# Expert rows added in memory to three tables by token, in place of six rows a token stored apart

### Which function is being tuned?

```python
scores = sigmoid(x_flat @ w_gate)                    # 2048 tokens, 64 experts
_, topk_idx = top_k(scores, 6)                       # six experts a token
w = take_along_axis(scores, topk_idx); w = w / w.sum(-1)
pos = place of (token, k) in its expert's queue      # valid while pos < CAP = 128
x_disp = zeros((64, 128, 256)).at[flat_e, pos].set(x_flat[token_ids], mode='drop')
g, v = split(einsum('ecd,edh->ech', x_disp, w_up))
out_r = einsum('ech,ehd->ecd', silu(g) * v, w_down)
y_ts = where(valid, out_r[flat_e, pos_c], 0.0)
routed = (y_ts.reshape(N, 6, C) * w[:, :, None]).sum(axis=1)
x = layernorm(x + shared + routed)                   # shared: an expert that every token passes
```

### Which lines change?

Each scatter adds its rows to one of three tables with one row for every token, taken in turn by the expert's number; a scatter waits until the one before it on its table has landed. The row sent with a token carries one integer destination, the token's number, in place of six, and the table of slots is zeroed with a destination out of bounds. The combine reads three rows a token: TensorE adds the first, the shared expert's output and the residual; GpSimd adds the other two.

```diff
-RW = D + 20
+RW = D + 15
+SUMS = 3
...
-        routed = nc.dram_tensor("routed", (TOK * TOPK, D), F32, kind="Internal").ap()
+        routed = [nc.dram_tensor(f"routed{n}", (TOK, D), F32, kind="Internal").ap() for n in range(SUMS)]
...
+        def added(eng, experts):
+            for n in range(SUMS):
+                eng.wait_ge(s_sum[n], 16 * len(range(n, experts, SUMS)))
...
 # SyncE: zeroing, the groups' loads, the read-back
-            sp.dma_start(routed.rearrange("(p r) w -> p r w", p=P),
-                         zero[:, 0:D].unsqueeze(1).broadcast_to([P, TOK * TOPK // P, D])).then_inc(s_zero, 16)
+            for table in routed:
+                sp.dma_start(table.rearrange("(p r) w -> p r w", p=P),
+                             zero[:, 0:D].unsqueeze(1).broadcast_to([P, TOK // P, D])).then_inc(s_zero, 16)
...
-                    sp.wait_ge(s_gy[(j - XBUF) % YBUF], 16 * EPT * ((j - XBUF) // YBUF + 1))
+                    added(sp, (j - XBUF + 1) * EPT)
...
-                rows = routed[b * L * TOPK:(b + 1) * L * TOPK, :].rearrange("(t p k) d -> p t (k d)", p=P, k=TOPK)
-                sp.dma_start(back[:, b % KBUF, :, :], rows).then_inc(s_back[b % KBUF], 16)
+                for n, table in enumerate(routed):
+                    rows = table[b * L:(b + 1) * L, :].rearrange("(t p) d -> p t d", p=P)
+                    sp.dma_start(back[:, b % KBUF, n, :, :], rows).then_inc(s_back[b % KBUF], 16)
...
 # TensorE: the combine
             for b in range(NB):
-                pe.wait_ge(s_back[b % KBUF], 16 * (b // KBUF + 1))
+                sums = halves(bank[b % 4])
+                if b >= 4:
+                    pe.wait_ge(S["e_sum"], b - 3)
                 for t in range(LT):
                     n = b * LT + t
-                    if n >= 4:
-                        pe.wait_ge(S["e_sum"], n - 3)
-                    sums = bank[n % 4][:, 0:D]
-                    mm(sums, hshared[:, n * P:(n + 1) * P], wex[0:HS, ET, 2 * D:3 * D], start=True, stop=False)
-                    for k in range(TOPK // 2):
-                        last = mm(sums, ident, back[:, b % KBUF, t, k * D:(k + 1) * D], start=False,
-                                  stop=k == TOPK // 2 - 1)
-                    last.then_inc(S["e_pe"], 1)
+                    mm(sums[:, t, :], hshared[:, n * P:(n + 1) * P], wex[0:HS, ET, 2 * D:3 * D], start=True, stop=False)
+                    mm(sums[:, t, :], ident, xtok[:, n, :], start=False, stop=False)
+                    if t == 0:
+                        pe.wait_ge(s_back[b % KBUF], 16 * SUMS * (b // KBUF + 1))
+                    last = mm(sums[:, t, :], ident, back[:, b % KBUF, 0, t, :], start=False, stop=True)
+                last.then_inc(S["e_pe"], 1)
...
 # VectorE: a group's gates, and the combine
-                V.tensor_tensor(both[:, j, :, :, :], row[:, :, GATE:RW].rearrange("p e (q k) -> p e q k", q=2),
-                                mine[:, j, :, :].unsqueeze(2).broadcast_to([P, EPT, 2, TOPK]), ALU.mult)\
+                V.tensor_tensor(mine[:, j, :, :], mine[:, j, :, :], row[:, :, GATE:GATE + TOPK], ALU.mult)\
                     .then_inc(S["g_mt"], 1)
...
-                for t in range(LT):
-                    n = b * LT + t
-                    dve.wait_ge(S["e_pe"], n + 1)
-                    V.tensor_tensor(lnE_in[:, b % 2, t, :], bank[n % 4][:, 0:D], xtok[:, n, :], ALU.add)\
-                        .then_inc(S["e_sum"], 1)
-                dve.wait_ge(S["e_sum"], (b + 1) * LT)
+                at(dve, "e_pe", b, 1, 1)
                 at(dve, "e_half", b, 1, 1)
-                V.tensor_tensor(lnE_in[:, b % 2, :, :], lnE_in[:, b % 2, :, :], half[:, b % 2, :, :], ALU.add)\
-                    .then_inc(S["e_acc"], 1)
-                at(dve, "e_acc", b, 1, 1)
+                V.tensor_tensor(lnE_in[:, b % 2, :, :], halves(bank[b % 4]), half[:, b % 2, :, :], ALU.add)\
+                    .then_inc(S["e_sum"], 1)
+                at(dve, "e_sum", b, 1, 1)
...
 # GpSimd: the scatters, and the combine
                 for i in range(EPT):
+                    n = j * EPT + i
+                    if n >= SUMS:
+                        pool.wait_ge(s_sum[n % SUMS], 16 * (n // SUMS))
+                    where = gx[:, j % XBUF, i, DEST:DEST + 1].bitcast(U32)
                     Gp.indirect_dma_start(
-                        out=routed, out_offset=bass.IndirectOffsetOnAxis(ap=where[:, j, i:i + 1], axis=0),
-                        in_=gy[:, j % YBUF, i, :], in_offset=None, bounds_check=TOK * TOPK - 1, oob_is_err=False)\
-                        .then_inc(s_gy[j % YBUF], 16)
+                        out=routed[n % SUMS], out_offset=bass.IndirectOffsetOnAxis(ap=where, axis=0),
+                        in_=gy[:, j % YBUF, i, :], in_offset=None, bounds_check=TOK - 1, oob_is_err=False,
+                        compute_op=ALU.add).then_inc(s_sum[n % SUMS], 16)
...
-                k = TOPK // 2
-                rows = [back[:, b % KBUF, :, n * D:(n + 1) * D] for n in range(k, TOPK)]
-                Gp.tensor_tensor(out=half[:, b % 2, :, :], in0=rows[0], in1=rows[1], op=ALU.add)\
-                    .then_inc(S["e_p"], 1)
-                at(pool, "e_p", b, 1, 1)
-                Gp.tensor_tensor(out=half[:, b % 2, :, :], in0=half[:, b % 2, :, :], in1=rows[2], op=ALU.add)\
-                    .then_inc(S["e_half"], 1)
+                Gp.tensor_tensor(out=half[:, b % 2, :, :], in0=back[:, b % KBUF, 1, :, :], in1=back[:, b % KBUF, 2, :, :],
+                                 op=ALU.add).then_inc(S["e_half"], 1)
```

More of the change, by code:

```diff
@@ L97, in mixed_kernel @@
         slots = keep_sb("slots", [P, LT, 8], U32)
-        dests_both = keep_sb("dests", [P, 2, LT, TOPK])
-        dests, dests_step = dests_both[:, 0, :, :], dests_both[:, 1, :, :]
+        dests_both = keep_sb("dests", [P, 2, LT], I32)
+        dests, dests_step = dests_both[:, 0, :], dests_both[:, 1, :]
         own = keep_sb("own", [P, E])
@@ L150, in mixed_kernel @@
         bout = send[:, 0, 0:D]
-        slot_int, own_int, dest_int = x3s[:, 0, 0:E].bitcast(I32), x3s[:, 0, E:2 * E].bitcast(I32), \
-            x3s[:, 1, 0:LT * TOPK].bitcast(I32)
+        slot_int, own_int = x3s[:, 0, 0:E].bitcast(I32), x3s[:, 0, E:2 * E].bitcast(I32)
         wqv_sb = sb("wqv_sb", [P, DT, QV])
@@ L211, in mixed_kernel @@
         mine = d_sb("mine", [P, ET, EPT, TOPK])
[L212 to L215, removed]
+        gates = d_sb("gates", [P, ET, EPT])
+        back = wex[:, 0:KBUF * LT, :].rearrange("p (n t) (k d) -> p n k t d", n=KBUF, k=SUMS)
         half = d_sb("half", [P, 2, LT, D])
@@ L232, in mixed_kernel @@
         s_gx = [sem(f"s_gx{n}") for n in range(XBUF)]
-        s_gy = [sem(f"s_gy{n}") for n in range(YBUF)]
+        s_sum = [sem(f"s_sum{n}") for n in range(SUMS)]
         s_back = [sem(f"s_back{n}") for n in range(KBUF)]
@@ L251, in mixed_kernel @@
                    g_mt h_up h_th h_v h_g h_h g_tr g_xa g_xb g_up g_th g_g g_h g_dn g_ya g_yb
-                   e_pe e_half e_p e_sum e_acc e_st e_var e_pow e_rstd e_ln""".split()
+                   e_pe e_half e_sum e_st e_var e_pow e_rstd e_ln""".split()
         S = {n: sem(n) for n in names}
@@ L378, in _ @@
                 if j >= XBUF:
-                    sp.wait_ge(s_gy[(j - XBUF) % YBUF], 16 * EPT * ((j - XBUF) // YBUF + 1))
+                    added(sp, (j - XBUF + 1) * EPT)
                 rows = xdisp[j * EPT * CAP:(j + 1) * EPT * CAP, :].rearrange("(e p) w -> p e w", p=P)
                 sp.dma_start(gx[:, j % XBUF, :, :], rows).then_inc(s_gx[j % XBUF], 16)
-            for n in range(YBUF):
-                sp.wait_ge(s_gy[n], 16 * EPT * len(range(n, GROUPS, YBUF)))
+            added(sp, E)
             for b in range(NB):
                 if b >= KBUF:
-                    at(sp, "e_pe", b - KBUF, LT, LT)
+                    at(sp, "e_pe", b - KBUF, 1, 1)
                     at(sp, "e_half", b - KBUF, 1, 1)
-                rows = routed[b * L * TOPK:(b + 1) * L * TOPK, :].rearrange("(t p k) d -> p t (k d)", p=P, k=TOPK)
-                sp.dma_start(back[:, b % KBUF, :, :], rows).then_inc(s_back[b % KBUF], 16)
+                for n, table in enumerate(routed):
+                    rows = table[b * L:(b + 1) * L, :].rearrange("(t p) d -> p t d", p=P)
+                    sp.dma_start(back[:, b % KBUF, n, :, :], rows).then_inc(s_back[b % KBUF], 16)
             for n in range(2):
@@ L515, in r_copies @@
                 sent_before(act, b)
-                act.wait_ge(s_zero, 32)
+                act.wait_ge(s_zero, 16 * (1 + SUMS))
                 nc.scalar.activation(send[:, :, 0:D], lnC[:, :, :], ACT.Copy).then_inc(S["c_copy"], 1)
@@ L561, in g_rows @@
                 act.wait_ge(S["g_dn"], j + 1)
-                act.wait_ge(S["g_mt"], 4 * j + 4)
+                act.wait_ge(S["g_mt"], 3 * j + 3)
                 if j >= YBUF:
-                    act.wait_ge(s_gy[j % YBUF], 16 * EPT * (j // YBUF))
+                    added(act, (j - YBUF + 1) * EPT)
```

(57 more changed lines are left out.)

### What does the profiler show before the change?

One profiled execution on the slowest core, in us unless ns is written; L12 is line 12 of the kernel. 1 busy time (PEld: TensorE's weight loads), 2 busy tenths in 40 slices (PEclk: granted clock), 3 DMA queues, 4 the chain that ended last, 5 costly groups with the idle time before them and its releaser, 6 DMA issues.

```text
span 779.9 us, 10797 instructions
## 1 busy us (share of the span) xinstructions
PE 581.7 (75%) x3542; PEld 432.0 (55%) x3542; DVE 463.6 (59%) x1399; ACT 244.1 (31%) x487; POOL 340.7 (44%) x396
## 2 busy tenths in 40 slices
PE   3647889999998998998998988962770347572394
PEld 1435668678677677677677677541440135451262
DVE  3756747659679679679579575151351326452086
ACT  1213304535444444344354323310430113331000
POOL 2707013024027337337328348038016427777475
PEclk9769989999999999999999996885685569877597
DMA  9999900000000100100101101027000055762792
GB/s 350 348 267 359 333 0 1 1 1 1 2 0 30 59 1 36 51 0 36 50 0 41 37 0 56 4 98 285 0 7 11 4 177 151 219 218 99 282 417 89
DMA packets 45877, 80.35 MB, mean 103 GB/s; under 512 B 4326, under 2 KB 35890, under 8 KB 45328
## 3 DMA queue, kind: packets, MB, share of 16 engines
q1 hardware_dynamic: 35008, 57.40, 22.2%
q0 software_dynamic: 7680, 17.22, 6.2%
q10 hardware_dynamic: 3152, 5.26, 1.8%
HBM read 38.93 MB, written 45.68 MB: 108 GB/s over the span
## 4 chain that ended last, share of the span: by engine, by line
PE 39%; DVE 27%; issue 11%; DMA 9%; POOL 9%; ACT 4%; DVEq 1%; POOLq 0%; ACTq 0%
PE ps L711 7%; PE ps L767 5%; PE ps L778 5%; PE ps L700 4%; DMA mix_gx<-xdisp 3%; POOL xdisp L1467 3%; PE ps L628 3%; DMA routed<-mix_gy,mix_where 3%; DVE uc L1006 2%; DVE lnC_in L1239 2%; POOL routed L1484 2%; PE ps L673 2%; DVE KT L1133 2%; PE ps L789 2%; PE ps L736 2%
## 5 line engine op out<-in xcount | busy, mean ns | idle before, releaser
L1467 POOL DMA_INDIRECT xdisp<-send,slots x96 | 99.3, 1034 | 30.8 <-issue 30.8
L486 ACT ACTIVATE store_c<-ps 128x1024 f32<-128x1024 f32 x64 | 62.1, 1022 | 63.8 <-PE ps L767 63.7
L1484 POOL DMA_INDIRECT routed<-mix_gy,mix_where x64 | 62.3, 973 | 33.6 <-issue 17.1
L1409 POOL TENSOR_TENSOR rstdA<-mvA,ln_eps 128x2 f32<-128x2 f32 x8 | 1.5, 193 | 158.6 <-DVE mvA L989 158.6
L700 PE MATMUL ps<-x1hi,w13hi 128*128 128x256 f32 x256 | 62.2, 326 | 9.2 <-DVE hT L1081 9.2
L711 PE MATMUL ps<-w_sb,hT 128*128 128x256 f32 x256 | 62.5, 395 | 2.2 <-DVE hT L1081 2.2
L1434 POOL TENSOR_TENSOR rs<-rs,mhalf 128x20 f32<-128x20 f32 x16 | 58.6, 3675 | 0.6
L711 PEld LDWEIGHTS ps<-w_sb,hT 128*128 128x128 f32 x256 | 48.1, 195 | 15.7 <-issue 7.2
L628 PE MATMUL ps<-xT,win 128*128 128x256 f32 (+1 forms) x192 | 53.1, 425 | 2.8 <-ACT uc L422 1.7
L700 PE MATMUL ps<-x1lo,w13hi 128*128 128x256 f32 x256 | 53.9, 293 | 0.0
L700 PE MATMUL ps<-x1hi,w13lo 128*128 128x256 f32 x256 | 53.7, 293 | 0.0
(11 more groups left out here) (221 smaller groups left out, 1307.1 us busy)
## 6 DMA issues: line engine op xcount, KB each, us to landing
routed<-send SPq DMA_DIRECT2D x1, 12288.0 KB, 88.1
mix_wex<-routed SPq DMA_DIRECT2D x8, 1536.0 KB, 10.4
xdisp<-send SPq DMA_DIRECT2D x1, 8832.0 KB, 56.0
mix_gx<-xdisp SPq DMA_DIRECT2D x16, 552.0 KB, 4.3
mix_wex<-in_wexp SPq DMA_DIRECT2D x1, 6144.0 KB, 21.6
xtok<-in_x SPq DMA_DIRECT2D x1, 2048.0 KB, 18.0
w13raw<-in_w SPq DMA_DIRECT2D x2, 1024.0 KB, 21.0
out<-mix_lnE ACTq DMA_DIRECT2D x8, 256.0 KB, 2.2
```

What stands on the lines that cost most here:

```text
L486: nc.scalar.activation(prob[n % 2][:, 2 * p:2 * p + 2, :], ps[:, 3 + 2 * p:5 + 2 * p, :], ACT.Exp)\
L1467: Gp.indirect_dma_start(out=xdisp, out_offset=bass.IndirectOffsetOnAxis(ap=slots[:, t, k:k + 1], axis=0), in_=send[:, t, :], in_offset=Non ...
L1484: Gp.indirect_dma_start(out=routed, out_offset=bass.IndirectOffsetOnAxis(ap=where[:, j, i:i + 1], axis=0), in_=gy[:, j % YBUF, i, :], in_o ...
```

### How long did it take before?

| | |
|---|---|
| time, median of 3 runs (lowest to highest) | 778.53 us (778.09 to 781.79) |
| the profiled execution's own time, its span | 781.72 us, 779.9 us |
| mean granted TensorE clock | 0.863 of full speed |
| busy: PE, DVE, POOL, ACT | 581.7, 463.6, 340.7, 244.1 us |
| POOL scatter into `routed` (L1484) | 64, 62.3 us busy, 973 ns each |
| POOL scatter into `xdisp` (L1467) | 96, 99.3 us busy, 1034 ns each |
| reading `routed` back (L390) | 8 transfers of 1536 KB, median 10.4 us to landing |
| zeroing `routed` (L370) | one transfer of 12,288 KB, 88.1 us to landing |
| 632.0 to 644.6 us: PE, DVE, ACT, POOL busy | 9.18, 6.60, 3.67, 0.00 us |
| 644.6 to 728.0 us: PE, DVE, ACT, POOL busy | 44.44, 36.63, 23.40, 62.27 us |
| 728.0 to 780.0 us: PE, DVE, ACT, POOL busy | 35.71, 31.08, 0.00, 29.37 us |

### What happened to the run time?

New time over old: 1.068, so slower.

The changed kernel takes 833.12 us (median of 4 runs, 831.4 to 835.54) against 780.16 us for the kernel before: a ratio of 1.068 (95% interval 1.063 to 1.073), 53 us slower. The profiled execution took 833.35 us; its span is 831.7 us.

What follows compares the result with a forecast made beforehand. The prediction took GpSimd's issuing of 64 scatters to bound the expert stage, then TensorE the combine. From 778.5 us it took off 13 for the combine and added 8 for scatter waits: 773.5 us, between 762 and 803.

Steps and rivals of the forecast that it cites:

- 1.28 us a scatter: Expert stage, 644.6 to 727.6 us: GpSimd issues 64 scatters, one every 1.28 us, and the other engines wait on it.
- the price of the addition on the landing alone: Scatter stage: the extra destination read adds 0.7 us to a landing; loaded ones reach 4.7 us, stretching the step to 1.6.
- strongest way to be slower: Scatter stage: landings of 6 us, step 2.0 us, 46 us more, kernel 812 us; slower by over 0.5% had chance 0.36.
- The waits between tables: Scatter stage: each scatter waits for the one three before; mean 0.13 us more over 64 scatters, 8 us in all.
- The extra landing time: Scatter landings: reading the destination too adds 0.7 us, an estimate, to plain landings of 2.44 us, or 4.05 beside a load.
- forecast to be 13 us shorter: Combine: 8 us from fewer matmuls, 2.3 from the first landing, 2.5 from VectorE's tail, together 13 us saved.
- the price of 2.4 GHz, 0.52 us each: Combine: one identity matmul of about 0.52 us removed per half batch, 2.12 to about 1.6 us, 8 us saved.
- The first batch's read-back: Start of the combine: the first landing, 6.18 us, should come in about 4, saving 2.3 us.
- the old tail: End of the combine: VectorE ran 7.7 us past TensorE's last matmul; without its additions 2.5 us come back.
- Halving the zeroing: Early in the kernel: frees DMA time on which the chain does not stand, size 0.

### Why was the prediction wrong?

**The main cause: an adding scatter holds GpSimd for 1.55 us, a plain one for 0.97.** GpSimd's issuing is what bounds the stage of the experts: 64 scatters in a row, one every 1.28 us in the kernel before. That kernel with nothing but the addition put on its scatters steps every 1.85 us, its stage takes 116.4 us in place of 80.5, and it takes 817.54 us against 787.21 on the same chip. The stage's 36 us stand for most of the 52 us by which the profiled spans of the kernels before and after differ (831.7 and 779.9 us). The prediction kept 1.28 us a scatter through its whole sum and put the price of the addition on the landing alone. This is the step that failed first: it treated the issue cost, the very thing that it had named as the bound, as untouched by the new operation, and no row of the trace had an adding scatter from which to say so. Its strongest way to be slower, landings of 6 us that stretch the step to 2.0 us and the stage by 46 us, came near the measured stage (43.8 us longer, a mean step of 1.97 us) by luck: landings took 3.9 us in the median and 5.5 at the most, and with the addition alone and no wait for a landing the stage was already 36 us longer.

**The waits between tables: the mechanism was right, the size nearly so.** The prediction said that a scatter which waits for the one three before would stall beside the groups' loads, 8 us in all. Measured: 124.3 us of stage with three tables, 116.8 with six, 7.5 us. But it came out so through two errors against each other. The extra landing time was 1.4 us (3.87 against 2.44, counted from the start of the instruction, which is itself 0.57 us longer) and not 0.7, and the longer issue gave each scatter 3 x 1.85 = 5.6 us to land and not 3.8. With plain scatters and the same waits the stage took 94.0 us in place of 80.5, 13.5 us more, of which 10.6 stand in gaps put down to a landing.

**The combine: forecast to be 13 us shorter, it became 8 us longer (60.0 against 52.3 us).** This is the second step that failed, and it makes 21 us of the miss where the issue time makes 36. The forecast took away matmuls at the price of 2.4 GHz, 0.52 us each. In the changed combine TensorE never got that clock: the granted clock is 0.50 to the end, three matmuls take 3.16 us where four took 2.12. The counts were right. When the same matmuls were put in another order, the two of each kind one after the other, the clock rose after 7 us, TensorE's work fell to 25.3 us (forecast: 16 x 1.6 = 26 us) and the combine to 37.1 us, 15 us below the kernel before. Of these 22.9 us between 60.0 and 37.1, the other order gave 8 x 0.3 = 2.4 us at the most at the same clock, by the 6.0 us a batch against 6.3; the low clock cost the changed kernel some 20 us. A matmul more in each half batch, read by nobody, also lifted the clock and took the combine from 60.0 to 48.9 us. With plain scatters and a scatter stage 30 us shorter the clock stayed low, and with the old combine behind the longer stage it rose; so it is the combine's own pattern and not what ran before it; which property of the pattern holds the clock down stays open. The Trainium skill, "TensorE: Matmul & The Clock Gate", section "Part 1: The HAM clock gate", says that the gate follows how busy the engine has lately been. The changed kernel's rows show an engine that is busy 10.00 us of 10.00 at half clock, so "busy" as a profile counts it does not tell; the measurement decides.

**Smaller terms.** The first batch's read-back had landed 4.9 us after its issue in place of 6.2: 1.3 us won, 2.3 forecast. After TensorE's last matmul VectorE ran on for 3.8 us in place of 5.6; the forecast had taken 7.7 us for the old tail, because it took the row of the last half batch but one for the last (TensorE's work ended at 769.5 us and not at 767.4). From VectorE's last instruction to the end of the span it was 2.9 us in place of 4.8. With TensorE's 12.8 us more of work these make the combine's 7.7. Halving the zeroing brought nothing that could be told from the spread, as forecast: the first scatter of the experts' rows started at 643.5 us after and 644.6 before, and between 640.5 and 647.2 in the other runs.

The spans add up: 36 us for the longer issue, 8 for the waits (124.3 - 116.4, where six tables in place of three gave 7.5), 1.4 for the last landing, 7.7 for the combine, less 1.1 for the earlier start: 52 us.

### What carries over to other kernels?

Where an engine's issuing is the bound, an operation moved into the DMA may be paid in issue time first, as here: have a trace of one such DMA before counting on it. Six megabytes less to read back did not buy back what the issuing lost. When matmuls are taken out of a stretch, ask whether what is left still lifts TensorE's clock; a stretch that looks full can run at half speed to its end, and the order of the same matmuls can decide it: look at the granted clock, not only at the busy time. To keep writes to one table apart, give each as many steps as its landing takes beside the loads, not on a quiet chip.

### What did the runs show of the hardware?

- An indirect scatter of 128 rows of 1 KB took GpSimd 0.97 us plain and 1.55 us with an addition, landed in 2.44 and 3.87 us when alone (3.9 in the median and up to 5.5 us with an addition in the changed kernel), and went out as 48 and as 144 packets of the same bytes in total.
- TensorE stayed at 1.2 GHz through 48.5 us without a gap, on three float32 matmuls of 256 columns in turn, one of them on 64 rows, at 3.16 us for the three. Six such matmuls ordered in pairs of like took 6.0 us in place of 6.3, and the clock rose to 2.4 GHz after 7 us. With a fourth matmul in each half batch it also rose after 7 us, and in the old combine, with four a half batch, after 4 us.
